# Product keys: the gate product and the up-projection of a step, done one step later

### What is the reference?

```python
s0 = jnp.einsum('bshq,kq->bshk', q0, k0)
s1 = jnp.einsum('bshq,kq->bshk', q1, k1)
ts0, ti0 = jax.lax.top_k(s0, DTK)          # DTK = 4
ts1, ti1 = jax.lax.top_k(s1, DTK)
comb_s = (ts0[..., :, None] + ts1[..., None, :]).reshape(B, S, H, DTK * DTK)
comb_i = (ti0[..., :, None] * DIMS[1] + ti1[..., None, :]).reshape(B, S, H, DTK * DTK)
top_s, pos = jax.lax.top_k(comb_s, TOPK)   # TOPK = 16
idx = jnp.take_along_axis(comb_i, pos, axis=-1)
w = jax.nn.softmax(top_s, axis=-1)
down = expert_down[idx]
up = expert_up[idx]
eh = jnp.einsum('bshkd,bsd->bshk', down, hidden_states)
eh = jax.nn.gelu(eh, approximate=False)
out = jnp.einsum('bshko,bshk->bso', up, eh * w)
```

### What was edited?

On VectorE the gate product of step n moves from the end of step n into step n + 1, behind the maxima of step n + 2, and the residual sum of step n moves behind the marking. On TensorE the up-projection of step n moves from behind the head sum of step n to ahead of the head sum of step n + 1, behind that step's pieces and scores. TensorE's first four steps are written out ahead of its loop.

```diff
                 def step(n, b, i, final):
@@ TensorE
                     if not (final and i >= 1):
                         scores(n + 3, b + (i + 3) // 2, (i + 3) // 2 % 2, (i + 3) % 2)
+                    if not isinstance(n, int) or n > 0:
+                        up(n - 1)
                     pe.wait_ge(gw_ok, n + 1)
                     for t in range(2):
                         pe.wait_ge(prod_ok, n * 2 + t + 1)
...
                     if i % 2 and not final:
                         turn_norms(b + 2 + i // 2)
-                    pe.wait_ge(gw_ok, n + 2)
-                    pe.wait_ge(o_left, n + 1)
-                    for t in range(2):
-                        for e in range(DC):
-                            last = nc.tensor.matmul(pO[:, t * D:(t + 1) * D], gw[:, e, t * P:(t + 1) * P], weights.upw[:, e, :],
-                                                    start=e == 0, stop=e == DC - 1)
-                    last.then_inc(o_ok, 1)
                     if i % 2 == 0 and not final:
                         pieces(b + 2 + i // 2, range(QCH, PIECES))
+                    if final and i == 3:
+                        up(n)
...
-                rounds(pe, step)
+                rounds(pe, step, first=1)
@@ VectorE
                     if after:
                         pair = Search(n + 1, (i + 1) % 2)
                         pair.best()
-                    if not (final and i >= 2):
-                        if i % 2 == 0:
-                            inverse(b + 1 + i // 2, (1 + i // 2) % 2)
-                    if not isinstance(n, int) or n > 0:
-                        onto_res(n - 1)
+                    if started:
+                        x = (i - 1) % 4
+                        leave(n - 1, b + (i - 1) // 2, x // 2, x % 2)
+                    if not (final and i >= 2) and i % 2 == 0:
+                        inverse(b + 1 + i // 2, (1 + i // 2) % 2)
                     if after:
                         pair.only_four()
                         pair.mark()
+                    if started:
+                        onto_res(n - 1)
+                    if after:
                         pair.mask()
                         pair.sums()
                         pair.shares()
-                    leave(n, b + i // 2, i // 2, i % 2)
                     if final and i == 3:
+                        leave(n, b + i // 2, i // 2, i % 2)
                         onto_res(n)
```

More of the change, by code:

```diff
@@ L786, in scores, with up @@
                     last.then_inc(sc_ok, 1)
+                def up(n):
+                    pe.wait_ge(gw_ok, n + 2)
+                    pe.wait_ge(o_left, n + 1)
+                    for t in range(2):
+                        for e in range(DC):
+                            last = nc.tensor.matmul(pO[:, t * D:(t + 1) * D], gw[:, e, t * P:(t + 1) * P], weights.upw[:, e, :],
+                                                    start=e == 0, stop=e == DC - 1)
+                    last.then_inc(o_ok, 1)
                 def step(n, b, i, final):
@@ L1018, in step @@
                     after = not (final and i == 3)
+                    started = not isinstance(n, int) or n > 0
                     if after:
```

### What does the profiler show before the change?

One profiled execution on the slowest core, in us unless ns is written; L12 is line 12 of the kernel. 1 busy time (PEld: TensorE's weight loads), 2 busy tenths in 40 slices (PEclk: granted clock), 3 DMA queues, 4 the chain that ended last, 5 costly groups with the idle time before them and its releaser, 6 DMA issues. The chain is left out here.

```text
span 2129.4 us, 32992 instructions
## 1 busy us (share of the span) xinstructions
PE 1814.8 (85%) x10302; PEld 920.4 (43%) x10302; DVE 1440.5 (68%) x4017; ACT 931.2 (44%) x1188; POOL 575.5 (27%) x453
## 2 busy tenths in 40 slices
PE   4999998888865783488999999899999998899997
PEld 3444555455554441122322222223222225677776
DVE  7458885599894896488888888788888852212111
ACT  4014432634320343145766676567666673131221
POOL 4000000399885456600101010111011012222221
PEclk7899999899987996578999999899999999999999
DMA  4200000000001447420303030212112006232320
GB/s 149 100 0 0 0 0 0 1 1 0 1 1 56 138 134 161 111 51 1 67 5 55 18 61 12 39 35 45 28 33 39 1 2 223 84 127 82 122 75 14
DMA packets 67036, 110.37 MB, mean 52 GB/s; under 512 B 15384, under 2 KB 50462, under 8 KB 64080
## 3 DMA queue, kind: packets, MB, share of 16 engines
q1 hardware_dynamic: 61520, 97.35, 17.1%
q0 software_dynamic: 5376, 11.27, 1.6%
HBM read 71.71 MB, written 40.18 MB: 53 GB/s over the span
## 5 line engine op out<-in xcount | busy, mean ns | idle before, releaser
L1890 DVE TENSOR_REDUCE at_peak<-at_pM 128x1 f32<-128x512 f32 (+3 forms) x1152 | 705.2, 657 | 151.4 <-PE at_pM L1757 86.0
L1849 ACT ACTIVATE at_prob<-at_pS 128x1024 f32<-128x1024 f32 (+3 forms) x640 | 541.9, 895 | 291.9 <-PE at_pS L1790 290.1
L1790 PE MATMUL at_pS<-op_q,op_k 128*128 128x512 bf16 (+7 forms) x1280 | 322.5, 369 | 4.3 <-ACT at_prob L1849 1.8
L1805 PE MATMUL at_pO<-at_prob,op_v 128*17 128x512 f32 (+3 forms) x2560 | 299.6, 540 | 24.3 <-POOL at_prob L1716 23.7
L1757 PE MATMUL at_pM<-op_k,op_q 64*128 64x512 bf16 (+3 forms) x1280 | 236.2, 374 | 81.8 <-DVE at_peak L1890 49.5
L1716 POOL TENSOR_SCALAR_AFFINE_SELECT at_prob<-at_prob 128x512 f32<-128x512 f32 x128 | 81.5, 637 | 779.7 <-ACT at_prob L1849 779.5
L1757 PEld LDWEIGHTS at_pM<-op_k,op_q 64*128 64x128 bf16 x1280 | 65.1, 94 | 407.9 <-DVE at_peak L1890 341.5
L1790 PEld LDWEIGHTS at_pS<-op_q,op_k 97*128 97x128 bf16 (+1 forms) x1280 | 95.4, 100 | 143.0 <-ACT at_prob L1849 58.0
L2098 PE MATMUL me_pH<-me_xT,ex_w 128*128 128x320 f32 x512 | 141.3, 437 | 0.6 <-DVE me_xT L2147 0.6
L2108 PE MATMUL me_pO<-ex_w,me_h 128*128 128x256 f32 x640 | 139.7, 379 | 0.6 <-ACT me_h L2129 0.6
L2108 PEld LDWEIGHTS me_pO<-ex_w,me_h 128*128 128x128 f32 x640 | 120.9, 190 | 17.3 <-ACT me_h L2129 1.1
(11 more groups left out here) (234 smaller groups left out, 2556.3 us busy)
## 6 DMA issues: line engine op xcount, KB each, us to landing
ex_w<-in_w SPq DMA_DIRECT2D x16, 1024.0 KB, 8.2
split_rows<-pj_parts SPq DMA_DIRECT2D x32, 384.0 KB, 3.3
op_q<-split_rows SPq DMA_DIRECT2D x96, 128.0 KB, 3.7
op_k<-split_rows SPq DMA_DIRECT2D x96, 128.0 KB, 4.1
moe_in<-ss_empty SPq DMA_DIRECT2D x20, 258.0 KB, 4.3
ex_xe<-moe_in SPq DMA_DIRECT2D x8, 645.0 KB, 4.4
v_padded<-pj_vp SPq DMA_DIRECT2D x32, 136.0 KB, 3.0
op_v<-v_padded SPq DMA_DIRECT2D x8, 544.0 KB, 3.7
```

The costliest lines, as they stand in the source:

```text
L1790: last = nc.tensor.matmul(pS[:, pair, odd, r * P:], k[0:ROWS_OF[odd], s, odd, pair, kt * P:(kt + 1) * P], q[0:ROWS_OF[odd], s, odd, pair, ...
L1805: last = nc.tensor.matmul(pO[32 * h:32 * h + VCOLS, r * P:], v[:, s, kt, h * VCOLS:(h + 1) * VCOLS], prob[:, step % RING, h, r * P:], star ...
L1849: nc.scalar.activation(prob[:, step % RING, pair * 2:pair * 2 + 2, r * P:], pS[:, pair, :, r * P:], ACT.Exp, scale=HD ** -0.5).then_inc(p_ ...
L1890: nc.vector.tensor_reduce(peak[:, pairs[0]:pairs[-1] + 1, odd, qs, ch], pM[:, bank, 0:len(pairs) * width].rearrange("p (r k) -> p r k", r= ...
```

### How long did it take before?

| what | value |
|---|---|
| time, median of 3 runs (lowest to highest) | 2130.75 us (2128.35 to 2131.59) |
| the profiled execution: its time, its span | 2131.2 us, 2129.4 us |
| busy in the whole span: PE, DVE, ACT, POOL | 1814.8, 1440.5, 931.2, 575.5 us |
| gate products of the 16 steps, first and last start | 425.7 and 675.2 us |
| DVE idle just before a gate product, until the head sum | 22.2 us in 10 waits |
| ACT idle until a gate product, before Gelu | 57.0 us in 6 waits |

### Did it help?

New time over old: 1.0141, so slower.

The changed kernel takes 2160.07 us (2157.04 to 2161.14, 4 runs) against 2129.55 us of the kernel before on the same chip (2127.20 to 2131.59, 4 runs). The ratio is 1.0141, 95% interval 1.0124 to 1.0159: slower by 30.5 us. The profiled execution took 2157.04 us, with a span of 2155.3 us.

What follows compares the result with a forecast made beforehand. VectorE and GpSimd were taken to run nearly level, with the pace of a pair of steps going through VectorE. 38 us more for up-projection waits, 20 us less for head-sum waits: +18 us, 2149 us, range 2136 to 2166.

Steps and rivals of the forecast that it cites:

- the pieces hang on the gate product through Gelu: TensorE, even steps: pieces wait for ScalarE's Gelu, which waits for the gate product; up-projection ends 14.0 to 14.8 us after it.
- would stand 7.5 to 8.3 us in steps 2, 4, 6, 8 and 10: VectorE before the residual sum: waits for the late up-projection five times, some 38 us more.
- in the last four steps the up-projection comes in time: End of product keys: the last four steps, like odd steps, were to add no wait for the up-projection.
- the head-sum wait: VectorE before the gate product: of 22.2 us in 10 waits, 17 to 22 us were to go as gain.
- VectorE's other work: VectorE in product keys: no change of its work entered the sum, which held only 38 us more and 20 us less.
- The way named for the other side: Pieces and scores done within 6.5 us, nothing added, about 2111 us; faster by over 0.2% had chance 0.10.
- The rival that the later gate product causes the loss: Stated with the follow-up runs: gate product behind the maxima, 3 us later, delays Gelu, pieces and scores; no chance given.
- the steps written out ahead of TensorE's loop cost time: Third theory, stated with the follow-up runs: TensorE's four steps written out ahead of its loop cost the time; no chance given.

### Why was the prediction right, and where its terms were off?

The main cause of the measured 30.5 us: TensorE's up-projection was put behind the next step's pieces and scores, while VectorE needs it in the middle of its search. VectorE stood 58.3 us in 9 waits for it, where it had stood 6.0 us in 2 waits before, and GpSimd, whose product needs the shares that VectorE computes behind this wait, stood 59.1 us for them instead of 18.1 us. Two kernels show the cause from both sides: with TensorE's move alone the time was 2186.76 us, ratio 1.0269, and with the changed kernel's up-projection put at the head of TensorE's step it was 2126.31 us, ratio 0.9986. With the residual sum put behind the shares, so that nothing of the search stands behind the wait, it was 2141.57 us, ratio 1.0060.

- The prediction said that in even steps the pieces hang on the gate product through Gelu, so the up-projection would end 14.0 to 14.8 us after it. Right in kind, a little short: it ended 14.1 to 15.6 us after it in the five steps, for instance 15.3 us (481.13 to 496.38) and 14.8 us (564.06 to 578.81).
- It said that VectorE, some 6.5 us after the gate product, would stand 7.5 to 8.3 us in steps 2, 4, 6, 8 and 10, 38 us in all. VectorE was there 6.3 us after it, and the five waits were 7.87, 9.14, 9.50, 8.64 and 9.24 us, 44.4 us. What made the up-projection later than forecast was the length of the pieces: they took 8.5 to 10.0 us (9.61 us at 483.26), where they had taken 7.5 to 8.1 us before (580.08 to 587.60, 7.5 us). By the granted clock TensorE ran the first of them at half clock.
- It said that in the last four steps the up-projection comes in time. Step 12 missed that: 6.05 us. There the scores wait behind Gelu, exponentials and the score copy, without any pieces. With 1.92 us in an early odd step, the new waits come to 52.3 us, where 38 us were named.
- It took 17 to 22 us off for the head-sum wait and counted them as gain. This was the step that failed most. The wait fell by 10.9 us, from 22.2 to 11.3 us: by 7.4 us at the first fifteen gate products and by 3.5 us at the last one, where 6.7 of 10.2 us stayed. And time that VectorE no longer waits is not yet time won: with VectorE's move alone the kernel took 2130.65 us, ratio 1.0001, and with the up-projection at the head of TensorE's step the waits were 7.7 us shorter and the kernel only 3 us faster.
- VectorE's other work was put at no change. Its busy time in product keys fell from 235.1 to 228.1 us with the same instructions, and the masks account for it (31.4 to 24.0 us). This made up for a part of the two errors above; it was not foreseen, and that part is luck.
- Idle and busy time add up to the stretch, as they must. VectorE's waits on other engines and on issue in product keys were 37.6 us before (22.2 + 6.0 + 3.6 + 3.1 + 2.7) and 78.1 us after (58.3 + 11.3 + 3.3 + 3.1 + 2.1), 40.5 us more, while its busy time fell by 7.0 us. 40.5 - 7.0 = 33.5 us, and the stretch grew by 33.1 us.
- The way named for the other side, pieces and scores done within 6.5 us because Gelu's wait does not hold them, did not come: ScalarE stood 97.4 us for the gate product before Gelu, 57.0 us before, and TensorE then for Gelu.

The forecast of 2149 us was 11 us short: the cost was put too low and the credit too high, both in the same direction. That the 2160 us lie in its range is owed to the range.

Where the gain stayed away can be read from all six kernels. Times are in product keys, in us; the waits of VectorE are those for the head sum and the up-projection, the waits of GpSimd those before its product, for the shares and the head sum:

| kernel | stretch | VectorE: waits | VectorE: busy | its masks | GpSimd: waits |
|---|---|---|---|---|---|
| before | 276.5 | 28.2 | 235.1 | 31.4 | 23.9 |
| changed | 309.6 | 69.6 | 228.1 | 24.0 | 63.1 |
| VectorE's move alone | 279.5 | 24.3 | 243.0 | 36.6 | 25.9 |
| TensorE's move alone | 337.1 | 96.6 | 227.5 | 23.4 | 89.8 |
| up-projection at the head | 276.2 | 20.5 | 243.4 | 36.9 | 24.4 |
| residual sum behind the shares | 293.5 | 31.5 | 249.0 | 40.4 | 39.1 |

The stretch goes with the waits of GpSimd, whose own busy time stayed between 232 and 239 us. In the two kernels that lost nothing VectorE waits less than before, but GpSimd waits as long as before, now for the head sum instead of the shares, and VectorE's instructions take some 8 us longer. That GpSimd set the pace there, and that this is why taking waits off VectorE won so little, is read from these rows; no run shows it by itself.

The rival that the later gate product causes the loss, by holding up Gelu, pieces and scores, fell: with VectorE's move alone nothing was lost. That the steps written out ahead of TensorE's loop cost time fell too: they were in the kernel of 2126.31 us.

That the half clock explains the excess of the pieces is read from the granted clock in the trace; no run took it away by itself. Nor was the tie between Gelu and the gate product cut in a run.

### What carries over to other kernels?

When an operation is put one step later, look at two queues: what stands ahead of it on the engine that does it, and what stands behind the wait on the engine that wants it. Here an operation of 2 us landed behind 11 us of work that itself waited for the same event. Before taking off a wait as gain, look apart at the waits at the very end of the stage (10.2 of the 22.2 us here), and ask what the other engine of about the same load will then wait for: with the up-projection at the head of TensorE's step VectorE's waits were 7.7 us shorter, GpSimd's were as long as before (24.4 against 23.9 us), and the stretch was 0.3 us shorter.

### What did the runs show of the hardware?

Behind an idle time TensorE ran at half clock, and what stood there paid for it. The view by stretches (its length, then busy time and instructions of PE, PEld, DVE, ACT and POOL, the granted clock, DMA share, GB/s), first pieces of an even step in the changed kernel:

```profile
483.30:487.10 3.80, 3.80 (x5) 1.73 (x6) 3.80 (x49) 3.59 (x5) 3.72 (x3) 0.50 0.00 0
606.00:609.80 3.80, 3.80 (x5) 1.73 (x6) 3.80 (x49) 3.58 (x5) 3.72 (x3) 0.50 0.00 0
```

And in the kernel before, during the up-projection and then during the first pieces:

```profile
577.50:578.50 1.00, 1.00 (x4) 0.82 (x4) 1.00 (x13) 0.98 (x1) 1.00 (x1) 0.50 0.00 0
...
580.10:583.70 3.60, 3.58 (x9) 1.31 (x7) 3.41 (x30) 3.59 (x4) 3.52 (x3) 1.00 0.00 0
```

After idling from 478.98 to 483.26 TensorE ran at 0.50 of its clock, the 1.2 GHz level, with 5 matmuls in 3.8 us; just before the idle time, from 478.00 to 479.00, it had been granted 0.98. In the kernel before, the up-projection stood ahead of the pieces. There the clock was 0.50 too at first, but the up-projection ran through that (2.77 us, against 1.89 us in the changed kernel), and the pieces got 1.00, the 2.4 GHz level, with 9 matmuls in 3.6 us. Over product keys the granted clock fell from 0.91 to 0.83. The Trainium skill, "TensorE: Matmul & The Clock Gate", section "Part 1: The HAM clock gate", says that "the default state is throttled, and activity releases the throttle", with these two levels. The trace agrees: 0.50 behind the idle time, 1.00 again from 488.50 on.

The time of VectorE's mask hung on GpSimd. It took 1.22 us at 497.13, with GpSimd idle (from 492.3 to 501.7), but between 1.22 and 3.24 us in the kernel before, where GpSimd was nearly always busy. Two masks beside GpSimd's sum over the halves of its product (the lower half of the heads plus the upper), first in the kernel before, then with the up-projection at the head of TensorE's step:

```profile
534.02 1.22 DVE L977 SCALAR_TENSOR_TENSOR pk_ex<-pk_rep,pk_ex 128x1024 f32<-128x1024 f32 x1
534.08 3.38 POOL L916 TENSOR_TENSOR pk_prod<-pk_prod 128x1024 f32<-128x1024 f32 x1
```

```profile
483.97 2.35 POOL L922 TENSOR_TENSOR pk_prod<-pk_prod 128x1024 f32<-128x1024 f32 x1
484.14 3.27 DVE L983 SCALAR_TENSOR_TENSOR pk_ex<-pk_rep,pk_ex 128x1024 f32<-128x1024 f32 x1
```

The mask that started 0.06 us ahead of the sum took 1.22 us, and the sum 3.38 us instead of 2.35 us. The mask that started 0.17 us behind the sum took 3.27 us and ended 1.09 us after it. The Trainium skill, "SBUF — State Buffer", section "SBUF: two separate sides", says that a VectorE operation with two SBUF inputs and a GpSimd operation that reads SBUF take a shared pair of ports as an exclusive lock, so that the later one blocks. The mask has two such inputs, and the two cases agree with that: the later one is longer by about what was left of the earlier one. All the fall of VectorE's busy time in the changed kernel is in the masks, and so is 5.2 to 5.5 us of its rise in the two kernels that lost nothing. No run changed the masks' start alone.
